# Expert rows kept in DRAM as fp16 high and low parts and loaded through a transposing DMA

**Trace summary.** How to read it: one execution, slowest core, us unless ns; L and a number is a source line. 1 busy time by engine, 2 the same in 40 slices (tenths; PEclk the granted TensorE clock), 3 DMA queues, 4 the chain that set the end, 5 groups by cost and what they waited for, 6 DMA issues and landing times.

```text
span 266.5 us, 5723 instructions
## 1 busy us (share of the span) xinstructions
PE 192.6 (72%) x1860; PEld 168.7 (63%) x1860; DVE 166.8 (63%) x540; ACT 128.0 (48%) x254; POOL 162.7 (61%) x198
## 2 busy tenths in 40 slices
PE   0399999999989895697742000399999989996051
PEld 0345969998989794665422000399899989995020
DVE  3879774461384745489888930148878878888042
ACT  2463084324303555538887100277778767883000
POOL 3069999599999554003777776106676656666240
PEclk9999999999999999599795555579999999999655
DMA  5900031350120225000111262347558575641393
GB/s 168 352 13 0 2 107 73 89 230 22 58 64 17 79 81 150 0 2 10 50 59 53 80 195 75 84 158 265 189 185 260 200 258 176 234 151 42 107 274 110
DMA packets 25533, 31.46 MB, mean 118 GB/s; under 512 B 3585, under 2 KB 16153, under 8 KB 25377
## 3 DMA queue, kind: packets, MB, share of 16 engines
q1 hardware_dynamic: 20832, 24.31, 28.0%
q0 software_dynamic: 2272, 4.69, 5.4%
q10 hardware_dynamic: 2400, 2.10, 2.7%
HBM read 14.13 MB, written 6.73 MB: 78 GB/s over the span
## 4 chain that ended last, share of the span: by engine, by line
POOL 32%; PE 22%; DMA 17%; DVE 10%; issue 7%; SPq 6%; ACT 3%; ACTq 1%; POOLq 0%
POOL ar_t L316 21%; PE ps L1002 11%; POOL expert_rows L454 5%; DMA wst<-in_w 4%; PE ps L1243 4%; DMA ar_t<-expert_rows 4%; DMA bandf<-in_band 3%; DMA ar_qf<-rank_rows 3%; POOL w1p L429 3%; PE ps L1102 2%; POOL w2p L429 2%; PE ps L1212 2%; SPq L387 2%; PE ps L1242 2%; SPq L385 2%
## 5 line engine op out<-in xcount | busy, mean ns | idle before, releaser
L316 POOL TENSOR_TENSOR ar_t<-bandf,pwt 128x640 f32<-128x640 f32 (+1 forms) x56 | 60.4, 1116 | 12.5 <-DVE ar_ln L707 12.5
L1049 PEld LDWEIGHTS ps<-ar_x,ar_t 128*128 128x128 f32 x480 | 54.4, 190 | 2.9 <-POOL ar_t L316 1.6
L1049 PE MATMUL ps<-ar_x,ar_t 128*128 128x128 f32 (+2 forms) x480 | 55.3, 274 | 1.2 <-POOL ar_t L316 1.2
L465 POOL DMA_INDIRECT rank_rows<-ar_t x39 | 37.6, 965 | 30.1 <-DVE ar_t L975 29.4
L454 POOL DMA_INDIRECT expert_rows<-ar_t,rt x32 | 32.1, 1004 | 26.5 <-ACT ar_t L602 18.0
L1002 PE MATMUL ps<-ar_ln 128*128 128x128 f16 x468 | 41.3, 226 | 0.0
L1002 PEld LDWEIGHTS ps<-ar_ln 128*128 128x128 f16 x468 | 36.1, 102 | 0.5
L955 DVE SCALAR_TENSOR_TENSOR ar_t<-ar_t 128x512 f16<-128x512 f32 x39 | 27.2, 698 | 13.6 <-ACT ar_t L490 11.9
L1002 PE MATMUL ps<-csh,bs 128*128 x156 | 35.2, 226 | 0.0
L1243 PE MATMUL ps<-w2p,ar_t 128*128 x156 | 34.2, 273 | 1.4 <-DVE ar_t L975 1.4
L1212 PE MATMUL ps<-cst,ar_t 128*128 128x128 f32 x39 | 11.8, 304 | 28.2 <-DMA ar_t<-expert_rows 28.2
(11 more groups left out here) (142 smaller groups left out, 376.3 us busy)
## 6 DMA issues: line engine op xcount, KB each, us to landing
ar_ln<-w1p SPq DMA_DIRECT2D x39, 256.0 KB
wst<-in_w SPq DMA_DIRECT2D x16, 256.0 KB, 2.9
ar_t<-expert_rows SPq DMA_DIRECT2D x39, 65.0 KB, 2.6
bandf<-in_band SPq DMA_DIRECT2D x3, 640.0 KB, 8.4
ar_ln<-in_x_tok SPq DMA_DIRECT2D x4, 256.0 KB, 4.2
ar_u<-in_x_ch ACTq DMA_DIRECT2D x1, 1024.0 KB, 4.8
ar_qf<-rank_rows SPq DMA_DIRECT2D x4, 256.0 KB, 5.5
ar_qf<-rank_rows ACTq DMA_DIRECT2D x4, 256.0 KB, 6.5
```

What stands on the lines that cost most here:

```text
L316: ins = engine.tensor_tensor(out[:, o, g0:g1], band, w.unsqueeze(2).unsqueeze(3).broadcast_to(shape), ALU.mult)
L465: pool.indirect_dma_start(back_d, bass.IndirectOffsetOnAxis(ap=meta[u][:, 1:2].bitcast(U32), axis=0), yy[u], None).then_inc(s_ysc[u], 16)
L1049: ins = mm_(out[:, :, y0:y1], th[h % 2][:, at:at + P], xpv[ty][:, :, g, y0 + dy:y1 + dy], start=dy == 2, stop=dy == 1)
```

**Old kernel.**

- time, median of 3 runs: 269.6 us (267.08 to 269.98)
- profiled execution, its own time: 268.52 us
- its span: 266.5 us
- TensorE matmul busy: 192.6 us (72%)
- VectorE busy: 166.8 us (63%)
- ScalarE busy: 128.0 us (48%)
- GpSimd busy: 162.7 us (61%)
- DMA issues `ar_ln<-w1p` (weights of a tile): 39, 256.0 KB each
- DMA issues `ar_t<-expert_rows` (rows of a tile): 39, 65.0 KB each, 2.6 us to landing
- DMA queue of SyncE and ScalarE (q1): 24.31 MB, 28.0% of 16 engines' span

**Reference program.**

```python
def _L0_ffn_ref(x, W_g, w1, b1, w2, b2):
    logits = jnp.einsum('bsh,he->bse', x, W_g)
    probs = jax.nn.softmax(logits, axis=-1)
    top_w, top_idx = jax.lax.top_k(probs, K)          # K = 2 of E = 8
    h = jnp.einsum('bsh,ehf->bsef', x, w1) + b1       # H = 128, 4H = 512
    h = jax.nn.gelu(h, approximate=False)
    expert_out = jnp.einsum('bsef,efh->bseh', h, w2) + b2
    sel = jnp.take_along_axis(expert_out, top_idx[..., None], axis=2)
    return jnp.einsum('bskh,bsk->bsh', sel, top_w)

# x: (8, 128, 16, 16) float32, so 2048 tokens of 128 channels
x = x + _L0_conv_ref(_ln_c(x), ...)   # linear attention: qkv, 5x5 depthwise and pointwise conv, projection, batch norm
t = _to_tokens(x)
t = t + _L0_ffn_ref(_ln_t(t), L0_ffn_W_g, L0_ffn_w1, L0_ffn_b1, L0_ffn_w2, L0_ffn_b2)
x = _from_tokens(t, x)
```

**Modification.** A row in DRAM keeps its 520 bytes: the 128 fp32 words now hold 128 fp16 high parts and then 128 fp16 low parts of the value times 32. ScalarE writes the normalised chunk in fp32 into a buffer and makes the high parts of four tiles in one operation; VectorE makes the low parts, and copies the words for the second choice. In the expert loop a tile's 128 x 256 fp16 values come in by one transposing DMA, already in the layout that the first layer reads. Gate and row number (8 bytes of each row) come by a transfer of their own into twelve small buffers. TensorE's transpose, the split by ScalarE and VectorE, and GpSimd's copy of gate and row number are gone from the loop. The declarations of semaphores are left out below.

```diff
@@ -57,7 +57,7 @@
 TAB = TILES + 9
 SPARE = TILES - K * NTOK // P
 U = 6
-XB = 3
+MB = 2 * U
 S = 32.0
 UN = 1.0 / (S * S)
 
@@ -174,7 +174,7 @@
 
         ar_ln.again()
         w1t = [ar_ln(2 * F, F16) for _ in range(U)]
-        xsh, xsl = [ar_ln(P, F16) for _ in range(XB)], [ar_ln(P, F16) for _ in range(XB)]
+        xT = [ar_ln(2 * P, F16) for _ in range(U)]
 
         ar_qf = Arena("ar_qf", 2 * NTOK)
         qf = [ar_qf(NTOK) for _ in range(2)]
@@ -210,10 +210,10 @@
         th = [ar_t(TW) for _ in range(2)]
         ar_t.again()
         rr = [ar_t(CT * CH * ROW).rearrange("p (t c) -> p t c", c=ROW) for _ in range(K)]
+        rh = [a.rearrange("p t c -> p (t c)").bitcast(F16).rearrange("p (t c) -> p t c", c=2 * ROW) for a in rr]
         hg = [ar_t(F) for _ in range(2)]
-        xs = [ar_t(ROW) for _ in range(U)]
         hh, hl = [ar_t(F, F16) for _ in range(2)], [ar_t(F, F16) for _ in range(2)]
-        meta = [ar_t(2) for _ in range(U)]
+        meta = [ar_t(2) for _ in range(MB)]
         yy = [ar_t(C) for _ in range(U)]
         ypart = ar_t(C)
         x2 = ar_t(NTOK)
@@ -368,23 +367,35 @@
             load_tables(0)
             sp.wait_ge(s_wl, WPIECES // 2)
             sp.wait_ge(s_q1, CH)
-            for u in range(XB):
+            for u in range(U // 2):
                 sp.dma_start(w1t[u], w1p[:, bass.ds(held[u][0] * (2 * F), 2 * F)]).then_inc(s_w1t[u], 16)
+
+            def load_rows(t, row):
+
+                sp.dma_start_transpose(xT[t % U].rearrange("p (s r) -> p s r", s=2), rows_d[bass.ds(row, P), 0:C].bitcast(F16)).then_inc(s_xl[t % U], 16)
+
+            def load_meta(t, row):
+
+                sp.dma_start(meta[t % MB], rows_d[bass.ds(row, P), C:ROW]).then_inc(s_ml[t % MB], 16)
+
             sp.wait_ge(s_fill, 16 * (E + 1))
             sp.wait_ge(s_sc, 16 * K * NT)
             for u in range(U):
-                sp.dma_start(xs[u], rows_d[bass.ds(held[u][1], P), :]).then_inc(s_xl[u], 16)
-            for u in range(XB, U):
+                load_rows(u, held[u][1])
+            for u in range(U // 2, U):
                 sp.dma_start(w1t[u], w1p[:, bass.ds(held[u][0] * (2 * F), 2 * F)]).then_inc(s_w1t[u], 16)
+            for u in range(U):
+                load_meta(u, held[u][1])
 
             def load(t, u):
                 expert, row = held[u]
 
-                sp.wait_ge(s_fT, t - U + 1)
-                sp.wait_ge(s_meta, t - U + 1)
-                sp.dma_start(xs[u], rows_d[bass.ds(row, P), :]).then_inc(s_xl[u], 16)
                 sp.wait_ge(s_L1, t - U + 1)
+                load_rows(t, row)
                 sp.dma_start(w1t[u], w1p[:, bass.ds(expert * (2 * F), 2 * F)]).then_inc(s_w1t[u], 16)
+                if t >= MB:
+                    sp.wait_ge(s_ysc[u], 16 * (t // U - 1))
+                load_meta(t, row)
 
             for t in range(U, TILES):
                 if t % U == 0:
@@ -450,30 +461,17 @@
                 pool.wait_ge(s_pos, c + 1)
                 pool.wait_ge(s_gate, c + 1)
                 for r, t in [(r, t) for r in range(K) for t in range(c * CT, (c + 1) * CT)]:
-                    pool.wait_ge(s_row1 if r else s_row0, c + 1 if r else t + 1)
+                    if t % CT == 0:
+                        pool.wait_ge(s_row1 if r else s_row0, c + 1)
                     pool.indirect_dma_start(rows_d, bass.IndirectOffsetOnAxis(ap=posu[:, r * NT + t:r * NT + t + 1], axis=0),
                                             rr[r][:, t, :], None).then_inc(s_sc, 16)
 
-            def keep_meta(t, u, loads):
-
-                pool.wait_ge(s_xl[u], 16 * loads)
-                nc.gpsimd.tensor_copy(meta[u].bitcast(U32), xs[u][:, C:ROW].bitcast(U32)).then_inc(s_meta, 1)
-
-
             def back(t, u):
                 pool.wait_ge(s_y, t + 1)
-                pool.indirect_dma_start(back_d, bass.IndirectOffsetOnAxis(ap=meta[u][:, 1:2].bitcast(U32), axis=0),
+                pool.indirect_dma_start(back_d, bass.IndirectOffsetOnAxis(ap=meta[t % MB][:, 1:2].bitcast(U32), axis=0),
                                         yy[u], None).then_inc(s_ysc[u], 16)
 
-            for t in range(3):
-                keep_meta(t, t, 1)
-
             def step(t, u, k, at):
-                if exists(at, 3):
-                    w, loads = (u + 3) % U, k + (u + 3) // U + 1
-                    if exists(at, 3 - U):
-                        pool.wait_ge(s_ysc[w], 16 * (loads - 1))
-                    keep_meta(t + 3, w, loads)
                 back(t, u)
 
             over_tiles(pool, step)
@@ -598,13 +596,15 @@
                 for t in range(c * CT, (c + 1) * CT):
                     ins = nc.scalar.activation(gexv[:, t % CT], gdv[:, t % CT], ACT.Exp, scale=smv[:, 4, t:t + 1])
                 ins.then_inc(s_ge, 1)
+                if c >= 2:
+                    act.wait_ge(s_row0, c - 1)
                 for t in range(c * CT, (c + 1) * CT):
-                    nc.scalar.activation(rr[0][:, t, 0:C], ps[6 + c % 2][:, t % CT * C:(t % CT + 1) * C], ACT.Identity,
-                                         bias=smv[:, 3, t:t + 1], scale=smv[:, 4, t:t + 1]).then_inc(s_row0, 1)
-
-                act.wait_ge(s_row0, (c + 1) * CT)
-                t = slice(c * CT, (c + 1) * CT)
-                copy(rr[1][:, t, 0:C], rr[0][:, t, 0:C]).then_inc(s_row1, 1)
+                    a = slice(t % CT * C, (t % CT + 1) * C)
+                    ins = nc.scalar.activation(hg[c % 2][:, a], ps[6 + c % 2][:, a], ACT.Identity, bias=smv[:, 3, t:t + 1], scale=smv[:, 4, t:t + 1])
+                ins.then_inc(s_xr, 1)
+
+                act.wait_ge(s_xr, c + 1)
+                copy(rh[0][:, c * CT:(c + 1) * CT, 0:C], hg[c % 2].rearrange("p (t c) -> p t c", c=C), S).then_inc(s_rhi, 1)
 
             o_copy(0, (0,))
             for c in range(CH):
@@ -635,19 +631,12 @@
                 copy(hh[b], hg[b], S).then_inc(s_fhh, 1)
 
 
-            for t in range(XB):
-                x_hi_ffn(t, t)
             gelu(0, 0, first=True)
             h_hi(0, 0, first=True)
-            act.wait_ge(s_L1, 1)
-            x_hi_ffn(3, 0)
             gelu(1, 1, first=True)
             h_hi(1, 1, first=True)
 
             def step(t, u, k, at):
-                if exists(at, 4):
-                    act.wait_ge(s_L1, t + 2)
-                    x_hi_ffn(t + 4, (u + 4) % XB)
                 if exists(at, 2):
                     gelu(t + 2, u % 2)
                     h_hi(t + 2, u % 2)
@@ -892,6 +881,15 @@
                 v.tensor_scalar(rr[0][:, t, C], gr, UN, None, ALU.mult)
                 v.scalar_tensor_tensor(rr[1][:, t, C], gexv[:, :, 1], UN, gr, ALU.mult, ALU.mult).then_inc(s_gate, 1)
 
+            def row_parts(c):
+
+                dve.wait_ge(s_rhi, c + 1)
+                t = slice(c * CT, (c + 1) * CT)
+                v.scalar_tensor_tensor(rh[0][:, t, C:2 * C], hg[c % 2].rearrange("p (t c) -> p t c", c=C), S, rh[0][:, t, 0:C],
+                                       ALU.mult, ALU.subtract).then_inc(s_row0, 1)
+                dve.wait_ge(s_row0, c + 1)
+                v.tensor_copy(rr[1][:, t, 0:C].bitcast(U32), rr[0][:, t, 0:C].bitcast(U32)).then_inc(s_row1, 1)
+
             norm1(0)
 
             dve.wait_ge(s_fill, 16)
@@ -907,6 +905,7 @@
                 gates(c)
                 if c + 1 < CH:
                     residual(c + 1)
+                row_parts(c)
                 if c == 0:
                     norm1(3)
 
@@ -946,33 +945,26 @@
             v.scalar_tensor_tensor(bs[0:n24, :], part[2], const("part")[0:n24, 2:3], bs[0:n24, :], ALU.mult, ALU.add).then_inc(s_sel, 1)
 
 
-            def x_lo_ffn(t, b):
-                dve.wait_ge(s_fxh, t + 1)
-                v.scalar_tensor_tensor(xsl[b], ps[X_BANK[b]][:, 0:P], S, xsh[b], ALU.mult, ALU.subtract).then_inc(s_fxl, 1)
-
             def h_lo(t, b):
                 dve.wait_ge(s_fhh, t + 1)
                 v.scalar_tensor_tensor(hl[b], hg[b], S, hh[b], ALU.mult, ALU.subtract).then_inc(s_fhl, 1)
 
-            for t in range(XB):
-                x_lo_ffn(t, t)
             h_lo(0, 0)
-            x_lo_ffn(3, 0)
             h_lo(1, 1)
 
             def step(t, u, k, at):
-                if exists(at, 4):
-                    x_lo_ffn(t + 4, (u + 4) % XB)
                 if exists(at, 2):
                     h_lo(t + 2, u % 2)
-                dve.wait_ge(s_meta, t + 1)
+                dve.wait_ge(s_ml[t % MB], 16 * (t // MB + 1))
                 dve.wait_ge(s_L2, t + 1)
                 if exists(at, -1):
                     dve.wait_ge(s_y, t)
+                if exists(at, -U):
+                    dve.wait_ge(s_ysc[u], 16 * k)
                 y = ps[6 + u % 2]
-                v.tensor_scalar(ypart, y[:, C:2 * C], meta[u][:, 0:1], None, ALU.mult).then_inc(s_ypart, 1)
+                v.tensor_scalar(ypart, y[:, C:2 * C], meta[t % MB][:, 0:1], None, ALU.mult).then_inc(s_ypart, 1)
                 dve.wait_ge(s_ypart, t + 1)
```

(32 more changed lines are left out.)

**Effect.** Change in run time: +18.5%.

The changed kernel takes 318.27 us (median of 4 runs, 317.18 to 320.89) against 269.28 us before: ratio 1.185, 95% interval 1.1749 to 1.1951. The profiled execution has a span of 315.2 us against 266.5, 48.7 us more.

What follows compares the result with a forecast made beforehand. SyncE's issuing of loads was taken to become the limit: +14 us for 33 tiles, +3.5 ahead of tile 6 and about +2 for later rows make +19.5; with a little for slower transposing issues, 291 us, range 278 to 314.

Steps and rivals of the forecast that it cites:

- SyncE becomes the limit: Expert loop: SyncE, with less than 1 us to spare in six tiles, rises to 2.15 us a tile and TensorE waits.
- The third load costs 0.58 us a tile: Expert loop: one more small transfer on SyncE adds about 0.58 us, so six tiles take 12.9 us.
- +14: Expert loop, on the last issue: 33 tiles at 2.15 us take 71 us, where before they took 57.
- If the transposing transfer issues as fast as the plain one: SyncE's loads: condition for 2.15 us a tile; slower issuing adds 33 us per microsecond, a little of which was allowed for.
- the condition: SyncE's loads in the expert loop: the transposing transfer issues as fast as the plain one.
- the sum: Whole kernel: the loop's issues, the small loads ahead of tile 6 and the later rows together add 19.5 us.
- Ahead of tile 6: Start of the expert stage: six small loads issued before tile 6 add 6 x 0.58 = 3.5 us.
- The later rows, +2 us: Row stage: GpSimd's first scatter waits for four tiles normalised, a high part and a low part, about +2 us.
- Nothing comes back behind the last issue: End of expert stage: TensorE ended some 8 us behind the last issue; a just-loaded tile needs about that, so little returns.
- The gain that was meant: Expert loop: TensorE's saving is lost in waiting; otherwise 1.6 us a tile, ending near 262 us; faster by over 1%: 0.08.

**Why the direction was right and the size too small.**

**The main cause.** SyncE issues every load of the expert loop, and the change made its issues of one tile go from 1.27 to 2.6 us, 33 tiles from 57.5 to 101.5 us. With the transposing load replaced by a plain one of the same bytes the kernel took 287.58 us instead of 318.27, and with one plain load of the whole row in place of both new loads 266.94 us, against 268.06 for the kernel before on that chip. So of the loss some 31 us are the transposing load (318.27 - 287.58) and some 21 the third load (287.58 - 266.94). The shares depend a little on the order: with the small load alone taken from SyncE the kernel took 294.27 us, which gives 24 us to the third load and 27 to the transposing one.

**SyncE becomes the limit: right, but it had been one already.** The prediction gave SyncE less than 1 us to spare in six tiles, from one group that took 9.41 us where TensorE needed 10.3. That group was the fastest of five; they took 10.8 us on average, and SyncE waited only 0.4 us in the whole loop. So there was nothing to spare. After, TensorE waits 37.0 us in 25 pieces ahead of the first layer. That it is the issuing and not the transfer was shown by having ScalarE issue the small load: the transfers were the same, and the kernel took 294.27 us, 24 less. The Trainium skill, "DMA: Bandwidth & Descriptors", section "Issuing engines are not separate DMA queues", says that initiating DMAs on several engines only saves the time on the sequencer, "which is usually small relative to the DMA itself". The first half agrees with that run. The second is no guide here: a transposing issue held SyncE for 1.19 of the 2.4 us from its start to the landing, and the weights' issue began 1.33 us after it, before that landing, so the transfers overlap where the issues of one engine do not.

**The third load costs 0.58 us a tile: right.** With plain loads only, the issues of a tile started 1.78 us apart instead of 1.27, so 0.51 us. All 33 tiles took 76.2 us instead of 57.5, which is 18.8 more and 0.57 a tile. The prediction had only +14, since it worked out 71 us from the fastest group and set them against the 57 that all groups had taken.

**"If the transposing transfer issues as fast as the plain one": this step failed.** The prediction took 0.38 us from the row of the plain load, and allowed about 2 us in all for more. The issue took 1.19 us. The missing 0.8 us on 39 tiles are some 31 us; with them in place of those 2 us the forecast of 291 becomes about 320, near the 318.3 measured. With plain loads in place of the transposing ones the kernel took 30.7 us less. The operation stood in no row of the kernel before, and the plain row beside it was a lower bound, not the likeliest value.

The Trainium skill, "Advanced Engine Details and Errata", section "X-Bar Transpose (TRN2)", has transposing DMAs as fast as regular ones. For the transfer the trace agrees: 2.4 us from the start of the issue to the landing, of which 1.19 are the issue, against 1.8 and 0.33 for a plain load of the same 64 KB, so 1.2 us behind the issue against 1.5, with the DMA engines busy for 0.42 of that stretch against 0.54. For the issue itself it does not: 1.19 us against 0.33.

**Where the condition held, the sum came out in part by luck.** With plain loads in place of the transposing ones the kernel took 287.58 us and its span was 19.1 us longer than before, where 19.5 were forecast. But the 33 tiles took 18.8 us more and not 14, and 4.4 us came back behind the last issue where nothing was expected. The two misses almost cancel.

**Ahead of tile 6: too small for the same reason.** 3.5 us were forecast for six small loads, which took 3.03. The stretch grew by 7.9 us, since six transposing issues took 8.45 us instead of 3.13.

**The later rows, +2 us: nearly right.** The first scatter went out at 125.9 us instead of 124.14, the first load of rows 1.2 us later.

**Nothing comes back behind the last issue: wrong by 4 us.** The stretch from the last issue to the last high part of the hidden values shrank from 8.0 to 3.7 us. Before, TensorE still had four tiles' first layers to start when the last issue ended; now it had two.

**The gain that was meant: there, but small.** Without the transpose TensorE takes 1.62 us a tile instead of 1.72. With one plain load per tile that left 266.94 us, ratio 0.9966 (0.9923 to 1.0009), which is no measurable gain: SyncE issued the 33 tiles in 57.8 us, as before (57.5), and TensorE cannot run ahead of its loads. The smaller load on VectorE, ScalarE and GpSimd was off the path.

**What to carry to other kernels.**

The engine that issues the loads is an engine with a period of its own, though its issues are not counted as busy: add up its issues and gaps per iteration, table reads too, and compare them with the iteration of the busiest compute engine before a transfer is added or split. Take the average over the whole loop and look at what that engine waits for; a single fast group makes it look as if there were time to spare. An operation that the trace does not have is priced with a range, with its nearest row as the lower end. Where the issuing engine is full, work taken off TensorE gains little: here one small load a tile moved to ScalarE's queue gave back 24.0 us, and the transpose taken off TensorE was worth 3.9 us at most.

**What the runs showed of the hardware.**

- A transposing load of 128 x 256 fp16 from DRAM held SyncE for 1.19 us, one of 128 x 128 for 1.11 us, a plain load of the same 64 KB for 0.33 us. The price of the transposing one is nearly the same for half of the bytes.
- With the transposing and the small loads 19,788 packets moved where 10,019 had (33 tiles, all queues), 15,152 of them under 512 B. The DMA engines had room for them: with SyncE's issues 1.96 us a tile instead of 2.6 they moved 161 GB/s instead of 127.
- A small load of 128 x 8 bytes costs SyncE as much as a large one: 0.44 us, against 0.33 to 0.38 for 64 KB. ScalarE issued the same small load in 0.34 us.
- Some issues are far longer than their like. One transposing issue took 2.22 us against a median of 1.19, a plain one of weights 1.75 against 0.49. What held them up was not tried.
- A read of six values from a tile table held SyncE for 0.7 to 1.9 us, and two of them stand between two groups of six tiles.
